# Rows of an expert block between the next block's columns, layer 0's keys ahead of the experts' sum, values of two tiles together

## The chip, the cores and the metric
One Trainium2 chip, eight cores, one program on each. Core c computes element c of the batch of eight, and no core waits for another. The time is that of the slowest core, in device microseconds. A core has TensorE (PE, matmuls), VectorE (DVE), ScalarE (ACT) and GpSimd (POOL), and SyncE (SP), which here only issues transfers. Each runs its own list of instructions in the order written; semaphores tie the lists together.

## The reference, cut to what matters
The input is x of shape (8, 2048, 1024). Two layers, each `x = x + attention(ln(x)) * silu(ffn(ln(x)))`:
```
xn = layernorm(x)                       # layer 0
s  = gqa_rope(xn)                       # 16 query heads, 4 key/value heads of 64, no mask, then Wo
g  = silu(moe(xn))                      # 16 experts of 512, the best 4 of a token, and a shared expert of 1024
x  = x + s * g
xn = layernorm(x)                       # layer 1
s  = causal_mha(xn)                     # 16 heads of 64, with biases
g  = silu(swiglu(xn))                   # hidden size 3072, int weights over 127
x  = x + s * g
```
In the experts, a token's row goes through `silu(x@gate) * (x@up) @ down` of its four experts, and the four results are summed with its weights. (In the code attention comes first in each layer; the kernel does the feed-forward part first, since both read xn.)

## The kernel before, in words
The order of the work on each engine is written out by hand; there is no planner. Stages follow each other: norm and router of layer 0, the shared expert, the experts in 47 blocks, the experts' sum (`t_combine`), layer 0's attention, then norm, feed-forward and attention of layer 1.

**An expert block** (b of 47) is 256 gathered token rows of one expert. POOL gathers the rows (`g_x`, two transfers on `m_x`) and, where the expert changes, its weights (`g_w`, 3.15 MB on `m_w`, one of three buffers; where it does not change, the transfer's indices are out of bounds and it moves nothing). The weights of block b+1 may go once block b-2 has done its rows: `g.wait_ge(m_d1, NT * (b - 2))` in `g_w`. PE transposes the rows (`t_tr`, 8 matmuls of 128 columns, once for each half j of 128 rows) into banks pb4 and pb5, which DVE (`v_turn`, `m_tv`) and ACT (`s_turn`, `m_ts`) copy out. `t_gu` does four steps ic; each is 8 gate matmuls into pst0 and 8 up matmuls into pst1, 256 columns wide. ACT takes silu, DVE multiplies it by the up columns (`m_h`). `t_dn` does the rows of half j: 4 + 4 matmuls of 512 columns into pb6 and pb7, copied out by ACT and DVE (`m_e0`, `m_e1`) and stored to y_d by SP. The order on PE is: the four steps of `t_gu(b)`, then transpose 0 of b+1, rows 0 of b, transpose 1 of b+1, rows 1 of b.

**The experts' sum** multiplies the shared expert's hidden values by its down weights (l_sd, loaded by SP after the last block) and adds, for each of 16 token tiles, the four stored rows that POOL gathers from y_d (`g_y`), through diagonal matrices that DVE makes.

**Attention** (`t_att`) first makes all keys and values (`t_kv`), with layer 0's keys rotated on the way, a matmul between two DVE steps. Their weights and the cosine table cs are loaded by POOL once the stage before has ended (`g_att`). Then 32 units of work qi, each a pair of heads with 512 queries, follow each other, called a head here; each has 16 tiles of 128 keys (kc) in layer 0 and 4, 8, 12 or 16 in layer 1. A tile has two score matmuls side by side, of 64 rows each (`t_scores`, L758 and L760, into pst0 or pst1), one exponential of 128 x 1024 by ACT (L929), and four value matmuls of 64 output columns (`t_av`, L783, L784, L787, L788). PE's step i: wait for exponential i, scores of tile i+2, perhaps a batch of units, values of tile i-1. Units are single 128 x 128 x 512 matmuls of the next queries (L711), of their rotation (L719, layer 0) or of the output projection of a quarter earlier (L731); the table in `units` says at which kc four (or five) of them are done.

Of the kernel before, what the change touches and what calls it, by code (L numbers as in the profile page):

```python
# [16 lines left out]
T = 2048  # L17
# [22 lines left out]
def build_program():  # L40
# [33 lines left out]
    cs2 = dt("cs2", [128, 2 * T], F32, kind="ExternalInput").ap()  # L74
# [57 lines left out]
    with (  # L132
# [57 lines left out]
        class Att:  # L190


            def __init__(self, L):
# [11 lines left out]
                o = 0  # L205
                self.kfm = o
                o += self.nkv * T
                self.vtm = o
                o += 16 * self.vwid
                self.q = [o, o + TC, o + 2 * TC]  # L210
                o += 3 * TC
                self.qt = o
                self.bvb = o
                o += TC if L == 0 else 1024
                self.pt = [o + 2 * TC * i for i in range(4)]
                o += 8 * TC
                self.sh = o
                self.oall = [o, o + NHC * TC]
                o += 2 * NHC * TC
                self.wqb = [o, o + 1024]  # L220
                self.wo_sb = o + 2048
                o += 2048 + 8192
                self.ones = o
                o += 64
                self.cs = self.cm = o
                o += 2 * T if L == 0 else 256
                assert o <= A16
# [112 lines left out]
        def g_experts(g):  # L340
# [30 lines left out]
        def g_att(g, a):  # L371
            L = a.L
            ffn_done(g, L)
            norm_done(g, L)
# [11 lines left out]
            g.dma_start(out=a16t[:, a.sh:a.sh + NHC * a.vwid], in_=a.wv).then_inc(c_vw[L], 16)  # L386
            for qi in range(32):
                qc, p = qi // 8, qi % 8
                if qi < 2:
                    g.wait_ge(c_kmm[L], 4 * (a.nkv - 1 + qi))  # L390
                else:
                    g.wait_ge(c_qmm[L], qi - 1)
                g.dma_start(out=a16t[:, a.wqb[p % 2]:a.wqb[p % 2] + 1024],  # L393
                            in_=a.wq[p]).then_inc(c_qw[L][p % 2], 16)
                if qi == 1:
                    g.dma_start(out=a16t[:, a.wo_sb:a.wo_sb + 8192].rearrange("r (p c) -> r p c", c=1024),
                                in_=a.wo.rearrange("p r c -> r p c")).then_inc(c_wo[L], 16)
# [7 lines left out]
        def _(g):  # L405
# [3 lines left out]
            g_ffn(g)  # L409
            g_att(g, atts[1])  # L410
# [147 lines left out]
        def t_gu(t, b):  # L558
            w = w_buf[(b + 2) % 3]
# [3 lines left out]
            for ic in range(4):  # L563
# [13 lines left out]
                i.then_inc(m_u, 1)  # L577

# [40 lines left out]
        def t_experts(t):  # L619
# [54 lines left out]
        def t_kv(t, a):  # L674
# [17 lines left out]
            for tt in range(16):  # L692
                for hf in range(a.nhalf):
# [3 lines left out]
                    for hc in range(NHC):  # L697
                        w0 = a.sh + hc * a.vwid + hf * 512
# [91 lines left out]
        def t_att(t, a):  # L790
# [3 lines left out]
            t_kv(t, a)  # L794
# [12 lines left out]
            for i in range(ntile):  # L807
# [7 lines left out]
                if i:  # L815
                    t_av(t, a, i - 1)
            t_av(t, a, ntile - 1)
# [52 lines left out]

        def s_experts(s):
# [10 lines left out]
            for b in range(NB):  # L882
# [7 lines left out]
                for j in range(NT):  # L890
                    if b + 1 < NB:
                        s_turn(s, b + 1, j)
                    s.wait_ge(m_d0, NT * b + j + 1)
                    if b:
                        s.wait_ge(m_yd[j], 16 * b)
                    s.activation(y_sb[j][:, 0:512], pb6[:, :], AF.Identity).then_inc(m_e0, 1)
# [238 lines left out]

        def v_experts(v):
            for j in range(NT):
                v_turn(v, 0, j)
            for b in range(NB):
# [9 lines left out]
                for j in range(NT):  # L1149
                    if b + 1 < NB:  # L1150
                        v_turn(v, b + 1, j)
                    v.wait_ge(m_d1, NT * b + j + 1)
                    if b:
# [129 lines left out]
        def v_att(v, a):  # L1283
# [3 lines left out]
            v_kv(v, a)  # L1287
# [152 lines left out]
```

## Time and profile before
| | |
|---|---|
| median of three runs | 2778.88 us (2701.87 to 2836.91) |
| profiled execution | 2697.98 us, span 2696.4 us on the slowest core (5) |
| spans of the eight cores | 2675.6 to 2696.4 us, granted clock 0.968 to 0.973 |
| PE busy | 2433.2 us, 90% of the span |
| PE weight loads | 1140.6 us, 42% |
| DVE busy | 1088.2 us, 40% |
| ACT busy | 1146.1 us, 43% |
| POOL busy | 339.6 us, 13% |
| the chain that ended last | PE 82%, DVE 6%, DMA 5%, issue 3%, ACT 2% |

The span runs from the first to the last instruction of the profiled core. Busy time of PE is modelled from pipelined matmuls, so a busy PE may still have slack between starts; starts are what to compare. "Issue" is time in which an engine waited for nothing that the profile shows. The stages by time: norm, router and shared expert to 231 us, experts to 787, the sum from 799 to 896, keys and values from 907 to 956, layer 0's attention from 967 to 1538, layer 1's attention from 2256 to 2662.

### The profile page before, as it was taken

The page shows a single profiled execution, that of the slowest core. Times are in us where ns is not written, and L with a number is a line of the kernel's source. Part 1 is how long each engine was busy: PE and PEld are TensorE (multiplying, and loading weights), DVE is VectorE, ACT ScalarE, POOL GpSimd, SP SyncE. Part 2 cuts the span into 40 slices and gives each one's busy share as a digit, 9 for nine tenths or more (in the row PEclk, how much of TensorE's full clock was granted, in tenths as well). Part 3 has the DMA queues.
Part 4 walks back from the last instruction along what each step waited for, and adds up shares of the span by engine and source line. Part 5 has one row for each costly group of instructions (what it writes and reads, how often), then busy time and mean ns, then how long its engine had stood idle before and what let it go on. Part 6 is the DMA issues. An engine that isn't in the chain of part 4 may idle for free.

```text
span 2696.4 us, 43645 instructions; the slowest of 8 cores (2675.6 to 2696.4 us)
## 1 busy us (share of the span) xinstructions
PE 2433.2 (90%) x15178; PEld 1140.6 (42%) x15178; DVE 1088.2 (40%) x1714; ACT 1146.1 (43%) x1536; POOL 339.6 (13%) x428
## 2 busy tenths in 40 slices
PE   1897999999979689999999848999999898999997
PEld 1445777777754232222222223444444343333332
DVE  4782333333321344445545461110210045775445
ACT  3422333333321059888888641111111002567773
POOL 0232222222226100000000001110110000000000
PEclk9998999999989899999999968999999999999999
DMA  7117546544555300011111054210220120121112
GB/s 223 36 48 243 195 137 231 181 127 147 178 176 170 118 18 20 20 41 48 45 47 44 32 172 164 74 60 1 77 73 24 40 90 24 48 71 48 50 38 79
DMA packets 68912, 246.48 MB, mean 91 GB/s; under 512 B 13728, under 2 KB 13760, under 8 KB 65760
## 3 DMA queue, kind: packets, MB, share of 16 engines
q0 software_dynamic: 35152, 151.93, 17.7%
q1 hardware_dynamic: 33552, 91.77, 10.3%
q8 instruction: 132, 2.16, 0.3%
q14 instruction: 76, 0.62, 0.1%
HBM read 290.56 MB, written 45.61 MB: 125 GB/s over the span
## 4 chain that ended last, share of the span: by engine, by line
PE 82%; DVE 6%; DMA 5%; issue 3%; ACT 2%; DVEq 2%; POOL 1%; another core or an unknown queue 0%; ACTq 0%; SPq 0%; POOLq 0%
PE pb L783 9%; PE pst L758 9%; PE pb L591 6%; PE pb L662 6%; PE pb L787 6%; PE pst L645 6%; PE pst L649 6%; PE pst L569 6%; PE pst L575 6%; PE pb L711 4%; PE pb L731 4%; PE pb L699 3%; PE pst L683 2%; DMA a32t<-x_in 1%; PE pst L522 1%
## 5 line engine op out<-in xcount | busy, mean ns | idle before, releaser
L929 ACT ACTIVATE a16t<-pst 128x1024 bf16<-128x1024 f32 (+1 forms) x832 | 755.5, 981 | 212.7 <-PE pst L760 144.3
L783 PE MATMUL pb<-a16t 128*64 128x512 bf16 (+1 forms) x832 | 325.5, 391 | 1.8 <-DVE a16t L1247 1.8
L784 PE MATMUL pb<-a16t 128*64 128x512 bf16 (+1 forms) x832 | 325.6, 391 | 0.0
L758 PE MATMUL pst<-a16t 64*128 64x512 bf16 (+1 forms) x832 | 309.9, 373 | 12.6 <-ACT a16t L929 11.9
L760 PE MATMUL pst<-a16t 64*128 64x512 bf16 (+1 forms) x832 | 311.9, 375 | 0.0
L788 PE MATMUL pb<-a16t 128*64 128x512 bf16 (+1 forms) x832 | 306.8, 369 | 0.0
L787 PE MATMUL pb<-a16t 128*64 128x512 bf16 (+1 forms) x832 | 305.5, 367 | 0.8 <-DVE a32t L1248 0.8
L1254 DVE RECIPROCAL a32t<-a32t 128x512 f32<-128x512 f32 x64 | 214.6, 3353 | 6.2 <-issue 0.4
L758 PEld LDWEIGHTS pst<-a16t 64*128 64x128 bf16 x832 | 76.9, 92 | 328.0 <-issue 326.4
L1176 DVE TENSOR_TENSOR a16t<-a32t,pst 128x512 bf16<-128x512 f32 x96 | 66.0, 688 | 362.0 <-PE pst L649 362.0
L645 PE MATMUL pst<-xn_sb,a16t 128*128 128x512 bf16 x768 | 183.1, 382 | 9.5 <-DMA a16t<-l_u 9.5
L783 PEld LDWEIGHTS pb<-a16t 128*64 128x64 bf16 x832 | 88.3, 106 | 223.5 <-issue 214.9
L649 PE MATMUL pst<-xn_sb,a16t 128*128 128x512 bf16 x768 | 182.4, 381 | 0.0
L1247 DVE CAST a16t<-pb 128x512 bf16<-128x512 f32 x64 | 44.2, 690 | 341.5 <-PE pb L788 341.5
L888 ACT ACTIVATE a32t<-pst 128x256 f32<-128x256 f32 x188 | 71.9, 383 | 249.8 <-PE pst L569 238.4
L1147 DVE TENSOR_TENSOR a16t<-a32t,pst 128x256 bf16<-128x256 f32 x188 | 79.2, 421 | 241.7 <-PE pst L575 157.0
L909 ACT ACTIVATE a32t<-pst 128x512 f32<-128x512 f32 x96 | 57.3, 597 | 270.9 <-PE pst L645 270.8
L662 PE MATMUL pb<-a16t 128*128 128x512 bf16 x768 | 166.1, 379 | 2.1 <-DVE a16t L1176 2.1
L393 POOL DMA_DIRECT2D a16t<-l_wq x64 | 34.4, 538 | 914.1 <-PE pb L711 861.6
L711 PE MATMUL pb<-xn_sb,a16t 128*128 128x512 bf16 x512 | 133.4, 385 | 13.0 <-DVE a16t L1236 8.8
L731 PE MATMUL pb<-a16t 128*128 128x512 bf16 x512 | 131.1, 390 | 15.1 <-DVE a16t L1256 15.1
L569 PE MATMUL pst<-a16t 128*128 128x256 bf16 x992 | 128.5, 273 | 1.4 <-DVE a16t L1147 1.4
(161 smaller groups left out, 3584.4 us busy)
## 6 DMA issues: line engine op xcount, KB each, us to landing
y_d<-g_sb SPq DMA_DIRECT2D x94, 256.0 KB
a32t<-x_in SPq DMA_DIRECT2D x32, 512.0 KB, 4.7
a16t<-l_wq POOLq DMA_DIRECT2D x64, 256.0 KB, 3.0
a32t<-x_res SPq DMA_DIRECT2D x32, 512.0 KB, 4.1
a16t<-l_g POOLq DMA_DIRECT2D x48, 256.0 KB, 3.0
a16t<-l_u POOLq DMA_DIRECT2D x48, 256.0 KB, 3.1
x_res<-a32t SPq DMA_DIRECT2D x16, 512.0 KB, 4.9
out<-a32t SPq DMA_DIRECT2D x16, 512.0 KB, 4.9
```

What stands on the lines that cost most here:

```text
L569: i = t.matmul(pb[n % 2][:, 0:SB], w[:, hc * 512 + ic * 128:hc * 512 + ic * 128 + 128], a16t[:, x0:x0 + SB], start=(hc == 0), stop=(hc == ...
L645: i = t.matmul(pb[tcc], a16t[:, f_ogb[wp] + hc * 128:f_ogb[wp] + (hc + 1) * 128], xn(hc, t0, TC), start=(hc == 0), stop=(hc == NHC - 1))
L649: i = t.matmul(pb[2 + tcc], a16t[:, f_oub[wp] + hc * 128:f_oub[wp] + (hc + 1) * 128], xn(hc, t0, TC), start=(hc == 0), stop=(hc == NHC - 1))
L662: i = t.matmul(pb[4 + n % 4], a16t[:, h0:h0 + 128], a16t[:, w0:w0 + 512], start=(ic == 0), stop=(ic == NIC1 - 1))
L711: i = t.matmul(pb6[:, :], a16t[:, a.wqb[wp] + hc * 128:a.wqb[wp] + (hc + 1) * 128], xn(hc, qi // 8 * TC, TC), start=(hc == 0), stop=(hc == ...
L758: t.matmul(ps[:, f:512], a16t[0:64, k0:k0 + 128], a16t[0:64, q0 + f:q0 + TC], start=True, stop=not diag)
L760: m = t.matmul(ps[:, 512 + f:1024], a16t[64:128, k0:k0 + 128], a16t[64:128, q0 + f:q0 + TC], start=True, stop=not diag)
L783: t.matmul(pb4[0:64, f:TC], a16t[:, v0:v0 + 64], pa, start=st, stop=sp)
L784: t.matmul(pb4[64:128, f:TC], a16t[:, v0 + 64:v0 + 128], pc, start=st, stop=sp)
L787: t.matmul(pb5[0:64, f:TC], one, pa, start=st, stop=sp)
L788: t.matmul(pb5[64:128, f:TC], one, pc, start=st, stop=sp).then_inc(c_av[L], 1)
L929: s.activation(a16t[:, pt:pt + 2 * TC].rearrange("p (h w) -> p h w", w=TC)[:, :, f:TC], pst[i % 2][:, 0:1024].rearrange("p (h w) -> p h w" ...
```

## The change
Four edits, all in the order and in addresses; the arithmetic is the same, but that cs2 is rounded to bf16 on the host and no longer by the transfer.

1. The rows of block b-1 are done after steps 0 and 1 of `t_gu(b)`, the transposes of b+1 after steps 2 and 3; ACT and DVE follow in the same order.
2. Layer 0's keys and values (`t_kv`, `v_kv`) stand before `t_combine`; their loads (`g_kv`) wait for the last block's rows (`m_d1`), and the first two query weights are loaded after three tiles of `g_y`. Layer 0's buffers get addresses that are free by then. Layer 1 keeps its order.
3. In both attentions the values of tiles i-1 and i are done together, in odd steps.
4. The batches of units move to even steps.

On PE, a block's end and the next one's start; pb4 and pb5 hold transposes, pst0 gate and pst1 up columns, pb6 and pb7 rows. Before:
```order
L569 MATMUL pst0<-a16t 128x256 [waits m_h]
L569 MATMUL pst0<-a16t 128x256 x7
L575 MATMUL pst1<-a16t 128x256 x8
L553 MATMUL pb4<-cst16,a16t 128x128 [waits m_x0,m_tv,m_ts]
L553 MATMUL pb4<-cst16,a16t 128x128 x3
L553 MATMUL pb5<-cst16,a16t 128x128 x4
L591 MATMUL pb6<-a16t 128x512 [waits m_h,m_e0]
L591 MATMUL pb6<-a16t 128x512 x3
L591 MATMUL pb7<-a16t 128x512 [waits m_e1]
L591 MATMUL pb7<-a16t 128x512 x3
```
Now:
```order
L597 MATMUL pst0<-a16t 128x256 [waits m_h]
L597 MATMUL pst0<-a16t 128x256 x7
L603 MATMUL pst1<-a16t 128x256 x8
L580 MATMUL pb4<-cst16,a16t 128x128 [waits m_tv,m_ts]
L580 MATMUL pb4<-cst16,a16t 128x128 x3
L580 MATMUL pb5<-cst16,a16t 128x128 x4
L597 MATMUL pst0<-a16t 128x256 [waits m_tv,m_ts,m_w1,m_h]
L597 MATMUL pst0<-a16t 128x256 x7
L603 MATMUL pst1<-a16t 128x256 x8
L623 MATMUL pb6<-a16t 128x512 [waits m_h,m_e0]
L623 MATMUL pb6<-a16t 128x512 x3
```
The rows moved behind the first pair of column groups of the next block, and a transpose now stands directly before the next block's first gate matmul, which waits for its copies.

On POOL, the transfers after the last block, now (before, the gathers of y_d followed the last gather of xn_d directly):
```order
L331 DMA a16t<-xn_d,idx 128x1024
L389 DMA a16t<-cs 128x4096 [waits m_d1]
L399 DMA a16t<-l_wk 128x1024 x2
L401 DMA a16t<-l_wv 128x2048
L345 DMA a16t<-y_d,idx 128x1024 [waits m_yd0,m_yd1]
L345 DMA a16t<-y_d,idx 128x1024 x11
L411 DMA a16t<-l_wq 128x1024 [waits c_kmm0] x2
L345 DMA a16t<-y_d,idx 128x1024 [waits e_dn]
L345 DMA a16t<-y_d,idx 128x1024 x3
```
The key and value loads moved ahead of the gathers, and two query loads stand between the third and the fourth tile's.

On PE, layer 0's attention, now: two tiles' scores, then two tiles' values (before, a tile's four value matmuls followed each pair of scores):
```order
L795 MATMUL pst0<-a16t 128x512 [waits c_exp0]
L797 MATMUL pst0<-a16t 128x512
L795 MATMUL pst1<-a16t 128x512 [waits c_exp0]
L797 MATMUL pst1<-a16t 128x512
L820 MATMUL pb4<-a16t 64x512 [waits c_exp0]
L821 MATMUL pb4<-a16t 64x512
L824 MATMUL pb5<-a16t 64x512
L825 MATMUL pb5<-a16t 64x512
L820 MATMUL pb4<-a16t 64x512 [waits c_exp0]
L821 MATMUL pb4<-a16t 64x512
L824 MATMUL pb5<-a16t 64x512
L825 MATMUL pb5<-a16t 64x512
```
The scores of the odd tile moved ahead of the even tile's values, and keep their wait for an exponential.

The diff, cut to its core:
```diff
-    cs2 = dt("cs2", [128, 2 * T], F32, kind="ExternalInput").ap()
+    cs2 = dt("cs2", [128, 2 * T], BF16, kind="ExternalInput").ap()
...
                 n = self.nkc[qi // 8]
                 if n == 4:
-                    batch = {1: (0, 4), 3: (4, 8)}
+                    batch = {0: (0, 4), 2: (4, 8)}
                 elif n == 8:
-                    batch = {1: (0, 4), 3: (4, 8), 5: (9, 13), 7: (13, 17)}
+                    batch = {0: (0, 4), 2: (4, 8), 4: (9, 13), 6: (13, 17)}
                 elif n == 12:
-                    batch = {1: (0, 4), 4: (4, 8), 7: (9, 13), 10: (13, 17)}
+                    batch = {0: (0, 4), 4: (4, 8), 6: (9, 13), 10: (13, 17)}
                 elif self.L:
-                    batch = {1: (0, 4), 5: (4, 8), 9: (9, 13), 13: (13, 17)}
+                    batch = {0: (0, 4), 4: (4, 8), 8: (9, 13), 12: (13, 17)}
                 else:
-                    batch = {1: (0, 4), 4: (4, 8), 9: (8, 13), 13: (13, 17)}
+                    batch = {0: (0, 4), 4: (4, 8), 10: (8, 13), 14: (13, 17)}
...
+            g_kv(g, atts[0])
             for tt in range(16):
                 g_y(g, tt)
+                if tt == 2:
+                    g_wq(g, atts[0], 0)
+                    g_wq(g, atts[0], 1)
...
+        def g_kv(g, a):
+
+            L = a.L
             if L == 0:
+                g.wait_ge(m_d1, NT * NB)
                 g.dma_start(out=a16t[:, a.cs:a.cs + 2 * T], in_=cs2[:, :]).then_inc(c_tab[L], 16)
             else:
+                ffn_done(g, L)
+                norm_done(g, L)
...
         def t_gu(t, b):
...
                 i.then_inc(m_u, 1)
+                if ic < 2 and b:
+                    t_dn(t, b - 1, ic)
+                if ic >= 2 and b + 1 < NB:
+                    t_tr(t, b + 1, ic - 2)
...
             for b in range(NB):
                 t_gu(t, b)
-                for j in range(NT):
-                    if b + 1 < NB:
-                        t_tr(t, b + 1, j)
-                    t_dn(t, b, j)
+            for j in range(NT):
+                t_dn(t, NB - 1, j)
+
+            t.wait_ge(m_h, 4 * NB)
+            t.wait_ge(m_e0, NT * NB)
+            t.wait_ge(m_e1, NT * NB)
+            t_kv(t, atts[0])
+            t.wait_ge(c_krope, 8)
+            t.wait_ge(c_vev[0], 16)
             t_combine(t)
...
                 for u in range(u0, u1):
                     t_unit(t, a, qi, u)
-                if i:
+
+                if i % 2:
                     t_av(t, a, i - 1)
-            t_av(t, a, ntile - 1)
+                    t_av(t, a, i)
...
-                for j in range(NT):
-                    if b + 1 < NB:
-                        v_turn(v, b + 1, j)
-                    v.wait_ge(m_d1, NT * b + j + 1)
-                    if b:
-                        v.wait_ge(m_yd[j], 16 * b)
-                    v.tensor_copy(y_sb[j][:, 512:1024], pb7[:, :]).then_inc(m_e1, 1)
+                    if ic < 2 and b:
+                        v_row(v, b - 1, ic)
+                    if ic >= 2 and b + 1 < NB:
+                        v_turn(v, b + 1, ic - 2)
+            for j in range(NT):
+                v_row(v, NB - 1, j)
             for tt in range(16):
+                if tt == 2:
+                    v_kv(v, atts[0])
```

## Rows read from the trace of the kernel before
**Rows 1.** Busy times by stretch (span, then us (instructions) of PE, PEld, DVE, ACT, POOL; clock).
```profile
231.00:787.30 556.30, 533.87 (x4428) 401.10 (x4425) 199.27 (x370) 181.34 (x370) 127.29 (x132) 1.00 0.52 176
...
967.10:1538.40 571.30, 567.62 (x3528) 164.80 (x3530) 275.67 (x291) 482.71 (x512) 15.05 (x28) 0.99 0.11 35
```

**Rows 2.** Timeline of a block's end: start, us, engine, line, operation, [idle before, releaser].
```profile
506.17 0.61 PE L553 MATMUL pb<-cst,a16t 128*128 128x128 bf16 x8
506.51 0.42 DVE L1147 TENSOR_TENSOR a16t<-a32t,pst 128x256 bf16<-128x256 f32 x1 [0.64 <-PE pst L575]
...
506.88 0.69 DVE L1133 CAST a16t<-pb 128x512 bf16<-128x512 f32 x1
...
507.18 1.89 PE L591 MATMUL pb<-a16t 128*128 128x512 bf16 x8 [0.40 <-DVE a16t L1147]
```

**Rows 3.** The chain of waits, one transpose group (start, us, what).
```profile
497.16 0.45 PE pb L553 x8
```

**Rows 4.** Timeline of the first block.
```profile
217.57 1.01 PE L553 MATMUL pb<-cst,a16t 128*128 128x128 bf16 x8 [1.05 <-DVE a16t L1133]
...
219.74 1.86 PE L569 MATMUL pst<-a16t,g_sb 128*128 128x256 bf16 x8 [1.16 <-DVE a16t L1133]
...
230.57 0.61 PE L553 MATMUL pb<-cst,a16t 128*128 128x128 bf16 x8 [1.99 <-DMA a16t<-xn_d,idx]
```

**Rows 5.** Timeline of POOL, one issue of expert weights.
```profile
367.83 1.00 POOL L308 DMA_INDIRECT a16t<-l_wx,idx  x1 [8.46 <-PE pb L591]
```

**Rows 6.** Busy times by microsecond; the last three are clock, DMA share, GB/s.
```profile
371.00:372.00 1.00, 1.00 (x12) 0.90 (x10) 0.38 (x1) 0.00 (x0) 0.26 (x1) 1.00 0.87 369
...
379.00:380.00 1.00, 1.00 (x12) 0.90 (x10) 0.69 (x1) 0.00 (x0) 0.11 (x1) 1.00 0.97 361
```

**Rows 7.** The page's DMA queues: the one of POOL.
```profile
q0 software_dynamic: 35152, 151.93, 17.7%
```

**Rows 8.** The chain of waits from the experts' end to the values.
```profile
785.11 2.02 PE pb L591 x8
...
799.16 3.57 PE pst L609 x8
...
804.04 1.73 PE pst L609 x8
...
894.95 0.88 PE pb L616 x4
...
897.81 9.44 DMA a16t<-l_wk
907.38 6.24 PE pst L683 x16
...
939.93 15.77 PE pb L699 x128
```

**Rows 9.** Timeline of layer 0's attention, two tiles and a batch.
```profile
1208.01 0.39 PE L758 MATMUL pst<-a16t 64*128 64x512 bf16 x1
...
1208.33 0.40 PE L783 MATMUL pb<-a16t 128*64 128x512 bf16 x1
...
1208.89 0.38 PE L758 MATMUL pst<-a16t 64*128 64x512 bf16 x1
...
1209.21 1.04 PE L731 MATMUL pb<-a16t 128*128 128x512 bf16 x4
...
1210.18 0.40 PE L783 MATMUL pb<-a16t 128*64 128x512 bf16 x1
...
1210.74 0.39 PE L758 MATMUL pst<-a16t 64*128 64x512 bf16 x1
...
1211.29 3.77 ACT L929 ACTIVATE a16t<-pst 128x1024 bf16<-128x1024 f32 x4 [0.70 <-PE pst L760]
```

**Rows 10.** Timeline of DVE in layer 1, heads of four tiles.
```profile
2277.24 0.75 DVE L1236 TENSOR_SCALAR a16t<-pb,cst 128x512 bf16<-128x512 f32 x1 [0.23 <-PE pst L765]
...
2283.62 0.75 DVE L1236 TENSOR_SCALAR a16t<-pb,cst 128x512 bf16<-128x512 f32 x1 [0.23 <-PE pst L765]
```

More of the change, by code:

```diff
@@ L204, in __init__ @@
                 self.xdst = x_res if L == 0 else out_t
[L205 to L227, printed above, removed]
+                if L == 0:
+                    self.vtm, self.kfm = 8192, 40960
+                    self.wqb = [57344, 45056]
+                    self.qt, self.ones, self.cs = 47104, 47616, 47744
+                    self.wv_sb, self.q = 51840, [53888, 54400, 54912]
+                    self.pt = [2 * TC * i for i in range(4)]
+                    self.oall = [12288, 12288 + NHC * TC]
+                    self.wo_sb = 24576
+                else:
+                    o = 0
+                    self.kfm = o
+                    o += self.nkv * T
+                    self.vtm = o
+                    o += 16 * self.vwid
+                    self.q = [o, o + TC, o + 2 * TC]
+                    o += 3 * TC
+                    self.bvb = o
+                    o += 1024
+                    self.pt = [o + 2 * TC * i for i in range(4)]
+                    o += 8 * TC
+                    self.wv_sb = o
+                    self.oall = [o, o + NHC * TC]
+                    o += 2 * NHC * TC
+                    self.wqb = [o, o + 1024]
+                    self.wo_sb = o + 2048
+                    o += 2048 + 8192
+                    self.ones = o
+                    o += 64
+                    self.cm = o
+                    o += 256
+                    assert o <= A16
                 self.ysum, self.rcf, self.rt = 0, TC, 2 * TC
@@ L385, in g_att, with g_wq @@
                             in_=a.wk[c]).then_inc(c_kw[L][c % 2], 16)
[L386 to L397, printed above, removed]
+            g.dma_start(out=a16t[:, a.wv_sb:a.wv_sb + NHC * a.vwid], in_=a.wv).then_inc(c_vw[L], 16)
+        def g_wq(g, a, qi):
+            L = a.L
+            p = qi % 8
+            if qi < 2:
+                g.wait_ge(c_kmm[L], 4 * (a.nkv - 1 + qi))
+            else:
+                g.wait_ge(c_qmm[L], qi - 1)
+            g.dma_start(out=a16t[:, a.wqb[p % 2]:a.wqb[p % 2] + 1024],
+                        in_=a.wq[p]).then_inc(c_qw[L][p % 2], 16)
+        def g_att(g, a):
+            L = a.L
+            ffn_done(g, L)
+            if L == 1:
+                g_wq(g, a, 0)
+                g_wq(g, a, 1)
+            g.dma_start(out=a16t[:, a.wo_sb:a.wo_sb + 8192].rearrange("r (p c) -> r p c", c=1024),
+                        in_=a.wo.rearrange("p r c -> r p c")).then_inc(c_wo[L], 16)
+            for qi in range(2, 32):
+                g_wq(g, a, qi)
         def g_end(g):
@@ L409, in _ @@
             g_ffn(g)
+            g_kv(g, atts[1])
             g_att(g, atts[1])
@@ L1134, in v_turn, with v_row @@
                           pb4[:, :].rearrange("p (h t) -> p h t", t=128)).then_inc(m_tv, 1)
+        def v_row(v, b, j):
+            v.wait_ge(m_d1, NT * b + j + 1)
+            if b:
+                v.wait_ge(m_yd[j], 16 * b)
+            v.tensor_copy(y_sb[j][:, 512:1024], pb7[:, :]).then_inc(m_e1, 1)
         def v_experts(v):
@@ L1148, in v_experts @@
                                     pb[2 + n % 2][:, 0:SB], ALU.mult).then_inc(m_h, 1)
-                for j in range(NT):
-                    if b + 1 < NB:
-                        v_turn(v, b + 1, j)
-                    v.wait_ge(m_d1, NT * b + j + 1)
-                    if b:
-                        v.wait_ge(m_yd[j], 16 * b)
-                    v.tensor_copy(y_sb[j][:, 512:1024], pb7[:, :]).then_inc(m_e1, 1)
+                    if ic < 2 and b:
+                        v_row(v, b - 1, ic)
+                    if ic >= 2 and b + 1 < NB:
+                        v_turn(v, b + 1, ic - 2)
+            for j in range(NT):
+                v_row(v, NB - 1, j)
             for tt in range(16):
+                if tt == 2:
+                    v_kv(v, atts[0])
                 if tt >= 2:
```

25 lines of the change are left out of this document (14 added, 11 removed).

## The prediction
> **What bounds the kernel now.** I read the stretches by stage first [rows 1]. TensorE (PE) is busy 534 of 556 us in the experts and 568 of 571 in layer 0's attention, where ScalarE (ACT) is busy 483. Then the chain of waits: PE is idle in two holes of some 12 us on either side of the experts' sum [rows 8]. So an order on PE decides, except where PE must wait for the exponentials. Last I read the timelines of a block and a head, which repeat. Outside the four stages below the programs do the same.
>
> **Experts: 46 times +0.64 us, the largest term.** A block before costs about 11.9 us. On PE it is 8 groups of 8 gate or up matmuls, two transposes (L553) and two row groups (L591). At the end of the columns [rows 2]: the transpose starts at 506.17, and the rows only at 507.18, held until DVE's last product (506.51, 0.42 long) is in. A transpose that nothing holds takes 0.45 [rows 3], so 1.01 - 0.45 = 0.56 us is waiting. Rows between the next block's columns remove this wait: the last product is long ready when they start.
>
> But in the new order the second transpose is the last thing before the next block's first gate matmul, which waits for both halves to be copied out (m_tv, m_ts). Before, 1.7 us of rows stood between them. DVE must first do the product of the last up columns, then the copy. In rows 2 that very pair follows a transpose: transpose 506.17, product 506.51, DVE copy 506.88 to 507.57. A product's end releases PE 0.25 us later (506.93 to 507.18). So PE goes on at 507.57 + 0.25 - 506.17 = 1.65 us after the transpose's start, 1.20 of them idle. The same bare sequence stands once in the trace: the second transpose of block 0 at 217.57 with columns at 219.74, "1.16 <-DVE" idle, its transposes still at about half speed [rows 4]. Net 1.20 - 0.56 = +0.64 a block, 46 blocks: **+29 us** (by 1.16 it would be +28).
>
> Two smaller terms. In block 0 PE waits until 230.57 for the second block's gathered rows [rows 4]; the last 1.75 us of columns now stand behind that wait and no longer before it: +1.8. And the gather of block b+1 has less time. It is issued behind the weights of b+1, which wait for the rows of block b-2; these now end in the middle of block b-1. From there to the first transpose of b+1 in the new order: the rest of the block (12.5 - 6.9) and three pairs of columns and two row groups (3 x 1.75 + 2 x 1.72 = 8.7) are 14.3 us, 13.4 from POOL's issue 0.9 later. Before it was some 20. A weight load issued at 367.83 keeps the DMA engines at 360 GB/s and more from 371 to 380 [rows 5, 6], so the gather behind it lands 12.2 to 14 us after issue. The wait is 0 to 0.6 us; about 15 blocks load anew (of the software queue's 151.93 MB [rows 7] the transfers of known size take some 95; the rest is 18 loads of 3.15 MB, three of them ahead of the loop). I take 0.3: +5. The bounds are 0, and 3 us each, if other traffic is in the way.
> By the Trainium skill's "DMA: Bandwidth & Descriptors", Anatomy of one DMA, a transfer takes 2.0 us plus its bytes over 436 GB/s; 3.15 MB and 0.5 MB then make an estimated 10.4 us and this term 0.
> Copies and row evacuations change only their place on ACT and DVE; both are under 40% busy there [rows 1], and their queues have the same order as PE's, so nothing stands ahead of what it waits for. The y writes are still a block apart. SP's queue is unchanged. Sum **+36**.
>
> **Layer 0's keys and values ahead of the sum.** Before [rows 8]: rows end about 787.1, the sum starts at 799.16 when its weights l_sd are in (12.05 idle); it ends at 895.8; the keys wait for wk until 907.38 (11.6); keys to 939.93, values to 955.7. After: the key loads (cs, half as many bytes to read; two wk; wv) go out with l_sd, so PE waits about as long as wk did behind cs, 9.4 us, plus 1 for company: 10.5. Then keys and values as before, 48.3 us, mostly at DVE's pace in the rotations; the sum; and from its end to the query the evacuation, 1.2. The y gathers are issued behind the key loads, and are covered by 48 us. The sum starts behind work and no longer behind a hole: its first eight matmuls took 3.57 us against 1.73 of the third eight, twice the time, as at half the clock, so -1.8. POOL's two query loads now stand ahead of the fourth tile's gather, behind the keys' end, which comes before the sum anyway. The output weights load under the first heads. Net: -12.05 - 11.6 - 1.8 + 10.5 + 1.2 = **-14**. Bounds: -5 (all loads in one crowd, 20 us) and -20.
>
> **Attention.** Call S the two score matmuls of a tile, A its four value matmuls, U a batch of four others. Starts in the trace [rows 9]: S to A 0.32, A to S 0.56, so a plain tile takes 0.88 or a little less; S to U 0.33, U to A 0.97. 512 columns at 2.4 GHz are 0.213 us: S is one such time (its two matmuls run side by side), A two, U four. What is over, 0.11, 0.13, 0.12 and 0.12, is the change of kind. Two plain tiles: S A S A, 1.75; S S A A has two changes fewer, 1.51. With a batch: S U A S A 2.72, S U S A A 2.60.
> The Trainium skill's "TensorEngine Tiling (Array Packing)", Key Properties, says that changing the tiling mode drains TensorE, which fits the direction; "TensorE: Matmul & The Clock Gate", Single matmul latency, has a constant of 166 ns warm. At an estimated 0.17 a change the terms of layer 1 would be near 30 us and not 19.
>
> But an exponential takes 0.94 (four in 3.77 [rows 9]), 1.88 a pair, more than 1.51: plain pairs now wait for ACT, and a pair's second S may go only when the exponential before it is over. S start to exponential start is 0.55 (1210.74 to 1211.29); its end to PE I estimate at 0.1 to 0.2, from the 0.25 of a DVE product in rows 2. From the last S before, at 0: next S 1.30; its partner 0.55 + 0.94 + 0.1 to 0.2 = 1.59 to 1.69; next S 2.9 to 3.0; batch; its partner 4.17 to 4.27. Before 4.47. A batch pair with two plain ones ends at 6.4 to 6.5 against 6.21, slower; two batch pairs running gain 0.12. A layer 0 head has batches at pairs 0, 2, 5, 7: 2 x (0.18 to 0.28) - (0.2 to 0.3) + 0.12 = 0.2 to 0.5. 24 heads: -5 to -12, I take **-8**. The first 8 have two batches only and are nearer to ACT's own 16 x 0.94 = 15.0: 0.
> Layer 1: heads of 4 tiles come 6.38 us apart with DVE idle for 0.23 before this operation [rows 10], so it is DVE's pace: 0. Heads of 8 have a batch in each pair: 4 x 0.12 x 8 = 4. Heads of 12: 4 x 0.12 + 2 x 0.24, x 8 = 8. Heads of 16 alternate: 4 x (0.18 to 0.28) x 8 = 6 to 9. Together **-19**; bounds -8 and -28. The waits for the evacuated banks are covered by the batch that is moved to the head's first tile.
>
> **The whole:** 36 - 14 - 8 - 19 = -5. The profiled execution took 2697.98 us (span 2696.4), so **2693**. The median of the three times shown, 2778.88, is 3% above that execution; less 5 it is 2774.
>
> **Rivals.**
> (a) Slower: the gathered rows come late. The place is the first transpose of block b+1, inside the columns of b; it decides from a landing later than 13.4 us behind the weights' issue. At block 0 PE waited for a gather, until 230.57 [rows 4]. At 3 us for each of 15 loads +40 more: 2733. Against it: the load of rows 6 keeps its pace until 380. 0.12.
> (b) The wait at the next block's first gate is not there, for instance because the copies are done before the product: the experts give -25 and the whole -66: 2632, 2.4% faster. The 1.16 us of rows 4 speak against it. 0.08.
> (c) The exponentials pace the paired tiles so fully that both attentions give nothing: +22, 2720. The 83% load of ACT speaks for it, the batches' 2.6 to 2.7 us of PE against 1.88 of ACT against it. 0.12.
> (d) The change does not do what it says at the keys: the key loads crowd with l_sd and the y writes, and the holes only move; +9, 2707. 0.08.
> The forecast, 2666 to 2720, has 0.60.
>
> **Numbers.** 2% (about what a measurement of this kernel tells from no change) is 54 us: faster takes (b) and a tail, 0.09; slower a heavy (a), 0.06; within 0.85. The range is 2655 to 2774: the forecast's own, (a), (c) and (d), and up to where the shown median less the gain lies.
>
> **What would show it.** Idle of PE before the gate columns of L597, on DVE's copy, 46 times about 1.2 us, and a block of 12.5 us; no wait at the rows; one hole of 10 to 11 us between rows and keys and none before the sum; PE waits on ACT in both attentions, of tens of us in sum, and layer 0's attention shorter by about 8 of its 571 us. A block of 11.4 us would refute the main term, landing times of the gathers the third; unchanged attentions the last.

## The result and the profile after

The changed kernel is slower: 2841.34 us median of ten runs (2784.21 to 3089.25), the kernel before 2736.96 (ten runs, 2699.73 to 3034.98). The ratio is **1.036, interval 1.030 to 1.042**, where 2693 us had been forecast within 2655 to 2774. Its profiled execution took 2831.72 us. Executions are fast or slow, the slow ones at a lower granted clock on one die: ratios and intervals are of fast ones alone, medians of all, and the profiled one counts as slow (four fast ones took 2695 to 2733 us on cores 0 to 3 and 2747 to 2814 on cores 4 to 7). Cores 4 to 7 are longer than cores 0 to 3 either way, so the spans of the cores come first.

Spans of the changed kernel: core, us from its first to its last instruction, mean clock.
```profile
core 1: 2695.6 us, clock 0.974
core 3: 2710.3 us, clock 0.970
core 5: 2778.9 us, clock 0.961
core 7: 2830.2 us, clock 0.955
```
Before, the eight spans were 2675.6 to 2696.4 us. Cores 0 to 3 are 11 to 23 us longer than before, cores 4 to 7 73 to 139 us. Where that lies is read from PE's waits.

Waits of PE, changed kernel, core 1 (waiting operation, what it waited for: us in sum, times, longest).
```profile
PE pst L597 <- DVE a16t L1178: 60.6, 46, 2.3
PE pst L795 <- ACT a16t L974: 33.0, 64, 2.3
...
PE pb L580 <- DMA a16t<-xn_d,idx: 13.8, 5, 7.5
```
The same, core 5.
```profile
PE pst L597 <- DVE a16t L1178: 115.3, 47, 3.0
```
The wait at the next block's first gate group is there, 46 times, as foretold; on core 1 it is 1.32 us each, on core 5 2.45. The wait at the rows of [rows 2] (now L623) is gone. Of the 13.8 us at the transposes (L580), 11.3 are two waits around the first block (7.5 before 214.7 us, 3.8 before 229.8); the kernel before waits 12.4 us for gathers on core 1, in 4 waits, 8.7 of them in front of the first block.

A block's end in the changed kernel, core 1.
```profile
505.40 0.94 POOL L331 DMA_INDIRECT a16t<-xn_d,idx  x1 [0.27 <-issue]
...
506.61 0.95 POOL L331 DMA_INDIRECT a16t<-xn_d,idx  x1 [0.27 <-issue]
...
507.04 0.61 PE L580 MATMUL pb<-cst,a16t 128*128 128x128 bf16 x8
507.38 0.42 DVE L1199 TENSOR_TENSOR a16t<-a32t,pst 128x256 bf16<-128x256 f32 x1 [1.12 <-PE pst L603]
...
507.86 0.69 DVE L1178 CAST a16t<-pb 128x512 bf16<-128x512 f32 x1
509.01 1.03 PE L597 MATMUL pst<-a16t 128*128 128x256 bf16 x8 [1.36 <-DVE a16t L1178]
```
The product follows the transpose as in [rows 2], but the copy's end (508.55) releases the gate group 0.46 us later, where I had put 0.25 from the product in [rows 2]. Here the copy also starts 0.48 us after the product, so it is 1.97 us from the transpose's start; in most blocks it starts 0.37 after it, as in [rows 2], and the whole is 1.87, not 1.65.

The same place on core 7, one of the longest cases.
```profile
494.44 1.00 POOL L317 DMA_INDIRECT a16t<-l_wx,idx  x1 [10.98 <-PE pb L623]
...
495.61 1.04 PE L597 MATMUL pst<-a16t 128*128 128x256 bf16 x8
495.71 0.95 POOL L331 DMA_INDIRECT a16t<-xn_d,idx  x1 [0.27 <-issue]
...
496.49 1.04 PE L603 MATMUL pst<-a16t 128*128 128x256 bf16 x8
496.93 0.95 POOL L331 DMA_INDIRECT a16t<-xn_d,idx  x1 [0.27 <-issue]
497.36 0.61 PE L580 MATMUL pb<-cst,a16t 128*128 128x128 bf16 x8
499.61 0.38 ACT L934 ACTIVATE a32t<-pst 128x256 f32<-128x256 f32 x1 [2.90 <-remote]
499.89 0.59 ACT L906 ACTIVATE a16t<-pb 128x512 bf16<-128x512 f32 x1
500.23 0.42 DVE L1199 TENSOR_TENSOR a16t<-a32t,pst 128x256 bf16<-128x256 f32 x1 [3.42 <-ACT a32t L934]
500.57 0.68 DVE L1178 CAST a16t<-pb 128x512 bf16<-128x512 f32 x1
501.81 1.81 PE L597 MATMUL pst<-a16t,g_sb 128*128 128x256 bf16 x8 [3.84 <-DVE a16t L1178]
```
Here PE starts its groups on time, up columns 0.88 us after the gate group and the transpose 0.87 after those, and yet silu (L934) starts only at 499.61, where it usually starts 1.19 us after its gate group, here that of 495.61. ACT, DVE and the gate group are all late by it. Just ahead stand POOL's two gathers (L331), and 1.27 us ahead of them the issue of weights (L317), which waited for the rows (L623). The gathers follow the weights' issue, the rows now end in the middle of a block, and so all three fall into its last steps. I call the late start the **hold**.

The chain of waits from the experts' end on, core 1, answers [rows 8].
```profile
832.83 0.99 PE pb L623 x4
834.94 7.86 DMA a16t<-l_wk
842.93 5.69 PE pst L720 x16
875.19 15.37 PE pb L736 x128
891.75 1.89 PE pst L641 x8
893.64 0.86 PE pst L648 x4
894.50 1.73 PE pst L641 x8
```
One hole of 9 us between rows and keys (forecast 10.5), 1.2 us and no hole before the sum, and its first eight matmuls at 1.89 us for 3.57.

By stage, from the marks that the releases give (last row group of the experts, first and last exponential of each layer):
```
                            before, cores 1, 5, 7    changed, cores 1, 5, 7   forecast
experts end at              785.2   787.1   785.2    833.8   903.3   953.2    +36
rows' end to 1st exp. (L0)  170.4   181.0   178.9    154.1   167.6   171.1    -14
layer 0's exponentials      569.3   569.2   569.2    567.2   566.3   567.0     -8
layer 1's exponentials      397.1   396.9   397.1    378.4   379.9   378.3    -19
```
So the loss is in the experts: 49 us on core 1, 116 and 168 on cores 5 and 7.

### The profile page after: what moved, and what is told of

The parts are those of the page before. It is cut to its first block, busy times and chain, and to the rows that moved or that the text cites. A ratio compares the mean times of both kernels' runs of the same rounds, so it can differ in the third digit from the quotient of the medians.

```text
span 2830.2 us, 43651 instructions; the slowest of 8 cores (2695.6 to 2830.2 us)
## 1 busy us (share of the span) xinstructions
PE 2430.8 (86%) x15178; PEld 1190.8 (42%) x15178; DVE 1089.8 (39%) x1714; ACT 1164.3 (41%) x1536; POOL 340.1 (12%) x428
## 4 chain that ended last, share of the span: by engine, by line
PE 73%; DVE 7%; issue 6%; ACT 5%; DMA 4%; another core or an unknown queue 3%; DVEq 2%; POOL 1%; ACTq 0%; SPq 0%; POOLq 0%
PE pst L795 8%; PE pb L820 6%; PE pb L623 6%; PE pb L699 6%; PE pst L682 6%; PE pst L603 6%; PE pst L686 6%; PE pst L597 5%; PE pb L824 5%; PE pb L748 4%; PE pb L768 4%; ACT a16t L974 3%; PE pb L736 2%; PE pst L720 2%
## 5 line engine op out<-in xcount | busy, mean ns | idle before, releaser
L974 ACT ACTIVATE a16t<-pst 128x1024 bf16<-128x1024 f32 (+1 forms) x832 | 775.1, 975 | 172.3 <-PE pst L797 103.9
L820 PE MATMUL pb<-a16t 128*64 128x512 bf16 (+1 forms) x832 | 314.4, 380 | 0.4 <-DVE a16t L1300 0.4
L821 PE MATMUL pb<-a16t 128*64 128x512 bf16 (+1 forms) x832 | 314.5, 380 | 0.0
L824 PE MATMUL pb<-a16t 128*64 128x512 bf16 (+1 forms) x832 | 302.6, 368 | 0.4 <-DVE a32t L1301 0.4
L825 PE MATMUL pb<-a16t 128*64 128x512 bf16 (+1 forms) x832 | 302.7, 368 | 0.0
L1199 DVE TENSOR_TENSOR a16t<-a32t,pst 128x256 bf16<-128x256 f32 x188 | 79.2, 421 | 379.7 <-PE pst L603 281.0
L934 ACT ACTIVATE a32t<-pst 128x256 f32<-128x256 f32 x188 | 72.0, 383 | 309.4 <-PE pst L597 237.2
L597 PEld LDWEIGHTS pst<-a16t 128*128 128x128 bf16 x992 | 94.6, 99 | 123.3 <-issue 99.3
```

The lines of the kernel that those rows point to most:

```text
L597: i = t.matmul(pb[n % 2][:, 0:SB], w[:, hc * 512 + ic * 128:hc * 512 + ic * 128 + 128], a16t[:, x0:x0 + SB], start=(hc == 0), stop=(hc == ...
L820: t.matmul(pb4[0:64, f:TC], a16t[:, v0:v0 + 64], pa, start=st, stop=sp)
L821: t.matmul(pb4[64:128, f:TC], a16t[:, v0 + 64:v0 + 128], pc, start=st, stop=sp)
L824: t.matmul(pb5[0:64, f:TC], one, pa, start=st, stop=sp)
L825: t.matmul(pb5[64:128, f:TC], one, pc, start=st, stop=sp).then_inc(c_av[L], 1)
L974: s.activation(a16t[:, pt:pt + 2 * TC].rearrange("p (h w) -> p h w", w=TC)[:, :, f:TC], pst[i % 2][:, 0:1024].rearrange("p (h w) -> p h w" ...
```

## Experiments: each part alone
The change taken apart into the kernel before with one part each. The times of a set are from one chip; no kernel is compared over sets but by its cores' spans.

**a_experts**, the experts' order alone. The order is a list of tokens that PE, ACT and DVE walk alike: c a step, d rows of b-1, D rows of b, t a transpose of b+1.
```diff
-        EORD = 'c0 c1 c2 c3 t0 D0 t1 D1'.split()
+        EORD = 'c0 d0 c1 d1 c2 t0 c3 t1'.split()
```


> The kernel before with the experts' new order alone (rows of b-1 after steps 0 and 1 of block b, transposes of b+1 after steps 2 and 3); keys, sum and attentions as before. Theory E: all of the loss is made here. On cores 0 to 3 the new wait before the next block's first gate group (1.36 us where I had 1.20) and a few late gathers cost 40 to 60 us against before; on cores 4 to 7 the same order makes the blocks 14 to 16 us long, so 110 to 200 us more. The run would be 2820 to 2900 us, ratio 1.04 to 1.07. Rival K: the long blocks of cores 4 to 7 come from another part of the change (addresses, loads, the attention's pairs), and this kernel is 2735 to 2755 us on all cores alike, ratio 1.015 to 1.02.

2854.95 us median (2822.07 to 2890.58; before 2719.41). The medians of the two groups of four cores:
```profile
die 0 (median of its cores): 2732.8 us, clock 0.969
die 1 (median of its cores): 2807.0 us, clock 0.965
```
Against medians of 2685.6 and 2687.6 us in the first profile before, +47 and +119: all of the loss, and both parts of it, are in this edit. K falls.

**a_keys**, keys ahead of the sum alone (edit 2 of the change on the kernel before).

> The kernel before with layer 0's keys and values ahead of the experts' sum and nothing else. The prediction's term is -14 us on every core (bounds -5 and -20): about 2686 us against 2700, ratio 0.993 to 0.998. Theory E expects that and cores 4 to 7 as long as cores 0 to 3. Rival K expects cores 4 to 7 longer than cores 0 to 3 by tens of us already in the experts.

2709.09 us median, ratio 0.997, interval 0.991 to 1.002, which cannot tell -14 from 0. The stage can: from the experts' end to the first exponential 155.3, 153.7, 157.3 us on cores 0 to 2, for 174.9, 170.4 and 167.4. The mean is -16 on cores 0 to 3 and -11 on cores 4 to 7, -13 over all eight.

**a_att**, values of two tiles and units at even steps, alone.

> The kernel before with values of two tiles together and the batches of units at even steps, in both attentions, and nothing else. The prediction's terms are -8 and -19: about 2673 us against 2700, ratio 0.985 to 0.993, with PE waits on the exponentials of tens of us. By its rival (c) the exponentials pace the pairs and the ratio is 1.00.

2719.49 us median, 2674.09 the lowest (before 2719.41 and 2692.97). Layer 1 took 378 to 380 us for 397, as forecast; layer 0 566.4 to 567.1 for 569.0, a quarter of the forecast. In layer 1 each term came as forecast: by heads of 4, 8, 12 and 16 tiles core 1 took 49.1, 84.1, 109.0 and 138.8 us for 49.3, 87.0, 117.3 and 144.6, so 0, -3, -8 and -6 for 0, -4, -8 and -6 to -9. In layer 0 the last 24 heads gained 3.7 us where 8 had been put, and the first 8 took 0.8 more.

**a_keysatt**, both.

> Keys ahead of the sum and pairs of tiles together, with the experts in the order of the kernel before: the change without its first edit. If the parts add up, -14 -8 -19 = -41 us: about 2659 us, ratio 0.983 to 0.988. If the experts' edit alone carries the loss, no core is longer than the kernel before's; if ratio is 1.0 or above, the parts work against each other.

The profiled run's cores 0 to 3 had spans of 2642 to 2648 us, 40 less than before: there the parts add. Cores 4 to 7 had 2646 to 2674, 16 to 37 less, so the lowest run is 2675.81, not the expected 2659.

## Experiments: the experts' block
The hold was now measured over all blocks: how much later DVE's product (L1199) starts after its up columns than the usual 1.21 us, median of those that are due 0.8 to 3.4 us after the first of the two gathers:
```
core          0     1     2     3     4     5     6     7
before      0.41  0.22  0.00  0.00  0.52  0.68  0.45  0.62
change      0.00  0.00  0.00  0.00  1.23  1.38  1.72  2.05
a_experts   0.00  0.00  0.00  0.00  1.24  1.38  1.14  1.33
b_gx        0.00  0.00  0.00  0.00  0.00  0.00  0.00  0.00
```
It is in the kernel before too. There the first gather goes 2.3 us into the block, in step 1, and the double banks of gate and up columns hide most of it.

Kernel before, core 7.
```profile
403.47 0.95 POOL L322 DMA_INDIRECT a16t<-xn_d,idx  x1 [0.27 <-issue]
...
404.36 1.04 PE L569 MATMUL pst<-a16t,g_sb 128*128 128x256 bf16 x8
404.69 0.95 POOL L322 DMA_INDIRECT a16t<-xn_d,idx  x1 [0.27 <-issue]
...
405.24 1.04 PE L575 MATMUL pst<-a16t,g_sb 128*128 128x256 bf16 x8
406.11 1.04 PE L569 MATMUL pst<-a16t,g_sb 128*128 128x256 bf16 x8
406.71 0.38 ACT L888 ACTIVATE a32t<-pst 128x256 f32<-128x256 f32 x1 [2.52 <-PE pst L569]
406.98 1.04 PE L575 MATMUL pst<-a16t,g_sb 128*128 128x256 bf16 x8
```
Silu of the gate group of 404.36 starts 2.35 us after it for the usual 1.19, and PE goes on every 0.87 us all the same.

**b_gx**: the gathers issued ahead of the weights.
```diff
             for b in range(2, NB):
                 g_x(g, b)
-                if b + 1 < NB:
-                    g_w(g, b + 1)
+                if b > 2:
+                    g_w(g, b)
```


> The experts' new order alone, with one more edit on POOL: the gather of block b is issued ahead of the weights of b and no longer behind them, so it goes out once the transposes of b-2 are done, at a block boundary, and not in the middle of the columns. Theory H (held releases): in the experts' new order POOL issues its two gathers always in step 3, and on cores 4 to 7 what PE releases between 0.8 and 3.2 us after the first of them reaches ACT and DVE 0.6 to 1.3 us late, which there delays the copies that the next block waits for. Away from step 3 the hold costs little: cores 4 to 7 come down from 2791 to 2822 us to within 15 us of cores 0 to 3, at 2735 to 2750. Rival P (a property of the die, as its clock): cores 4 to 7 stay 60 us or more above cores 0 to 3. The wait before the next block's first gate group stays about 1.3 us a block in either case; late gathers go.

2738.39 us median, ratio 1.013, interval 1.009 to 1.018.
```profile
die 0 (median of its cores): 2720.2 us, clock 0.972
die 1 (median of its cores): 2733.4 us, clock 0.970
```
The hold is gone from the table, and with it 74 us on cores 4 to 7 (61 to 85 a core); P falls. The waits for gathers past the first block are gone too: 8.2 to 13.3 us in a_experts on cores 0 to 3; the median span of these cores is 13 us lower in b_gx. But a hold does not go just because nothing is due in its time. One block of b_gx, core 7:
```profile
509.09 0.94 POOL L324 DMA_INDIRECT a16t<-xn_d,idx  x1 [3.29 <-PE pb L555]
...
511.68 0.42 DVE L1194 TENSOR_TENSOR a16t<-a32t,pst 128x256 bf16<-128x256 f32 x1 [2.55 <-PE pst L577]
```
In over 40 of the blocks the product was due some 2.6 us after the first gather, and silu 1.7 us, both inside the time of theory H's hold, and both came on time. In b_gx the gathers no longer follow the weights' issue by 1.27 us (4.29 us lie between them) and PE has just run dry when they go; which of the two ends the hold, no run separates. What is left is the wait for the copies, on core 7 as on core 1.
```profile
PE pst L567 <- DVE a16t L1163: 59.3, 46, 1.6
```
That is core 7: 1.29 us a block. On cores 0 to 3 the experts' stage is 39 us longer than before, 46 x 0.85, and a steady block takes 12.75 us for 11.91. That is the forecast's 0.64 and the 0.21 by which the release was under-sized.

**b_half**: transpose 1 between gate and up columns of step 3.
```diff
-        EORD = 'c0 d0 c1 d1 c2 t0 c3 t1'.split()
+        EORD = 'c0 d0 c1 d1 c2 t0 g3 t1 u3'.split()
```


> The experts' new order alone, with the second transpose one column group earlier, between the gate and the up columns of step 3. Theory W (the wait for the copies at the next gate is the loss on cores 0 to 3): 0.87 us more cover, so the wait falls from about 1.3 to 0.4 us a block, 46 times, -35 to -40 us less a wait of the second transpose for the copies of the first, some 0.5 us a block (-23 us): cores 0 to 3 at 2700 to 2720 against 2732. Theory H: the held releases of cores 4 to 7 still hit transposes and copies, so these stay above 2760. A rival to W, that the loss is late gathers, expects no gain.

Cores 0 to 3 at 2704.5 to 2720.6 us, as W says: on core 1 the wait on DVE's copies is gone from the gate, with some 0.4 us a block left there and 0.2 at the transposes. Cores 4 to 7 stay held: 2749 to 2837 us in the profile and 2754 to 2780 in the lowest run (2781.26), most of them above the 2760 expected. 2851.19 us median.

**b_cover**: both copies covered by a step.
```diff
-        EORD = 'c0 d0 c1 d1 c2 t0 c3 t1'.split()
+        EORD = 'c0 d0 c1 d1 t0 c2 t1 c3'.split()
```


> The kernel before with another order in the experts alone: rows of b-1 after steps 0 and 1, transpose 0 of b+1 after step 1 (behind the rows), transpose 1 after step 2, then step 3. Both copies are covered by a step of 1.75 us, and the rows wait for nothing. Theory W: the 0.56 us of waiting goes and no wait comes, so cores 0 to 3 are 0.5 to 0.56 x 46 = 23 to 26 us under the kernel before (2684): about 2660. The transposes need their gathered rows 4 us earlier, so late gathers give back 0 to 20 us of it. Theory H: on cores 4 to 7 the hold falls on step 2, transpose 1 and step 3; some 0 to 1 us a block is exposed, 2665 to 2710.

A miss: ratio 1.026, interval 1.019 to 1.033. Waits of PE on core 5:
```profile
PE pb L555 <- DMA a16t<-xn_d,idx: 43.4, 10, 6.3
PE pb L611 <- DVE a16t L1194: 18.8, 34, 0.9
```
The wait at the gate is gone, but the earlier transposes now wait 43 us for gathered rows that are issued behind weights, where I had allowed 20, and held products are late for the rows. Cores 0 to 3 ran at a clock of 0.89 in the profile; in the three lowest runs they took 2702 to 2725 us, where about 2660 and 0 to 20 more were expected.

**b_cover_gx**: the same, with b_gx's edit.

> As b_cover, with the gathers issued ahead of the weights, so that none is late. Theory W: cores 0 to 3 about 2660 us. Theory H: the gathers now go out behind transpose 1 of b-2, in step 3 and step 0 of the next block, where gate and up banks are double: cores 4 to 7 within 15 us of cores 0 to 3, the run at 2665 to 2680, ratio 0.985 to 0.995.

```profile
die 0 (median of its cores): 2665.9 us, clock 0.970
die 1 (median of its cores): 2673.5 us, clock 0.970
```
The experts end at 764 us in the mean of the cores for 784, and all cores are within 16 us. On core 7 a product due 3.0 us after the first gather is still 0.7 us late, where gate and up banks are double. Lowest run 2678.26 (before 2698.52), median 2848.68 of five. Neither edit alone beats the kernel before (1.013 and 1.026), both together do. b_gx's edit in the order of the kernel before was not run.

**d_third**: is it each gather that holds? A third one per block, in the experts' new order.
```diff
                                      ).then_inc(m_x[b % 2], 16)
+            if b >= 2:
+                g.wait_ge(m_xx[b % 2], 16 * (b // 2))
+            x0 = o_xt[b % 2] + 2048
+            g.indirect_dma_start(a16t[:, x0:x0 + 1024], None, xn_d[:, :],
+                                 bass.IndirectOffsetOnAxis(ap=idx[:, c:c + 1], axis=0),
+                                 ).then_inc(m_xx[b % 2], 16)
```


> The experts' new order alone, with a third gather per block behind the two (the second one's rows again, into memory that nothing reads; 256 KB more a block). Theory I (each gather holds PE's releases for a time on the held die): on the four cores of the held die the hold goes on to about 4.6 us after the first gather instead of 3.2, the copies of the second transpose and with them the next block come later still, and the experts' stage is 45 to 70 us longer than in the experts' order alone (where rows ended at 906 to 916 us on the held cores); on the four free cores, where no hold shows, it is 0 to 10 us longer (rows ended at 827 to 842). Rival J (the hold comes from something else at this place of the block, not from the gathers): all eight cores change alike, by 0 to 10 us.

In this set and the one before, it was cores 0 to 3 that were held (in c_pairs the table's row is 0.54, 0.69, 0.44, 0.61 and four times 0.00). Core 1:
```profile
512.90 0.95 POOL L324 DMA_INDIRECT a16t<-xn_d,idx  x1 [0.27 <-issue]
...
514.12 0.95 POOL L324 DMA_INDIRECT a16t<-xn_d,idx  x1 [0.27 <-issue]
...
515.33 0.95 POOL L330 DMA_INDIRECT a16t<-xn_d,idx  x1 [0.27 <-issue]
516.98 0.42 DVE L1202 TENSOR_TENSOR a16t<-a32t,pst 128x256 bf16<-128x256 f32 x1 [3.19 <-remote]
```
The product comes 4.08 us after the first gather. Medians of the hold on cores 0 to 3: 2.02, 2.28, 1.14 and 2.71 us; on cores 4 to 7 0.19, 0.19, 0.00, 0.00 (the 0.19 at a clock of 0.81). The held cores' experts ended at 990 to 1037 us for 887 to 916, but their clock was 0.80 to 0.83 up to 500 us and 0.90 to 0.92 from there to 780, and cores 4 and 5, not held, ended at 941 and 947 at 0.81; so the stage's time does not give the size. The wait at the gate does: 148 to 168 us in sum on the held cores for 109 to 123 on those of a_experts, and 59 on the four free cores, at either clock, for 59. That is some 40 us where 45 to 70 were forecast for the stage. The free cores 6 and 7 ended at 834 to 837, unchanged. I stands: a further gather lengthens the hold, three cores out of four by the table; J falls.

**c_change_gx**: the whole change with b_gx's edit.

> The whole change with the one edit on POOL: gathers issued ahead of the weights. Theory H and the wait at the next gate (W) together: the held releases and the late gathers go, the 1.3 us wait at each block stays. Parts: +34 (b_gx on cores 0 to 3), -40: cores at 2675 to 2700, all eight alike, the run 2685 to 2705, ratio 0.995 to 1.003, where the change itself stood at 1.036. If the loss of the change had another cause beside these, cores 4 to 7 stay above 2730.

Ratio 1.001, interval 0.996 to 1.006, cores 2684 to 2703 us. As expected. With one pair of lines moved on POOL the change is no longer slower; the wait at the gate still eats what keys and attention give.

## Experiments: the attention, and the whole

**c_pairs**: values of two tiles, units as before.
```diff
-                if i:
+                if i % 2:
                     t_av(t, a, i - 1)
-            t_av(t, a, ntile - 1)
+                    t_av(t, a, i)
```


> The kernel before with values of two tiles together, the batches of units at their old steps. From the first to the last exponential: layer 0 took 569 us before and 567 with the change's attention, layer 1 397 and 378. If the pairs alone give it, layer 0 is 566 to 568 and layer 1 378 to 382; if the batches' place matters (an odd step then has scores, units, and two tiles' values in one run, an even one nothing but scores), layer 0 is 570 or more.

Layer 0 took 598.5 us, layer 1 396 to 398: the pairs alone give nothing and cost layer 0 29 us. The gain needs the units' new place; that place without the pairs was not run. With units in an odd step the next scores came 2.49 us after the last (1214.24 to 1216.73, core 1), while the two exponentials take 1.88.

**c_spread**: eight small batches in layer 0.
```diff
-                    batch = {0: (0, 4), 4: (4, 8), 10: (8, 13), 14: (13, 17)}
+                    batch = {0: (0, 2), 2: (2, 4), 4: (4, 6), 6: (6, 8),
+                             8: (8, 11), 10: (11, 13), 12: (13, 15), 14: (15, 17)}
```


> The attention's pairs with layer 0's units in eight batches of two or three instead of four of four or five, one in every pair. Theory S (plain pairs wait for the exponentials, which is where 6 of the 8 us forecast for layer 0 went): a pair with two units takes PE 1.51 + 0.43 + 0.24 = 2.18 us, more than the two exponentials' 1.88, so the waits on ACT of some 24 us fall under 5 and a head takes 17.4 us for 17.7: layer 0 at 557 to 562 us from the first to the last exponential. Rival: the pairs' gain is eaten by something else (the changes of kind cost more than 0.12 us): 567 or more.

558.5 to 559.4 us on all cores. PE's waits on ACT in this stage, a_att and c_spread, core 1:
```profile
PE pst L774 <- ACT a16t L956: 23.9, 51, 2.1
```
```profile
PE pst L775 <- ACT a16t L957: 10.0, 27, 2.3
```
S stands, with 10 us of waiting left where I had said under 5. A plain pair of a_att shows the term that was wrong.
```profile
1205.62 0.37 PE L774 MATMUL pst<-a16t 64*128 64x512 bf16 x1
1205.75 2.85 ACT L956 ACTIVATE a16t<-pst 128x1024 bf16<-128x1024 f32 x3 [0.28 <-PE pst L776]
...
1206.92 0.39 PE L774 MATMUL pst<-a16t 64*128 64x512 bf16 x1
...
1207.84 0.37 PE L774 MATMUL pst<-a16t 64*128 64x512 bf16 x1 [0.52 <-ACT a16t L956]
```
The scores of 1205.62 are the pair's second, but the exponential that starts at 1205.75 is the first one's. Theirs starts at 1206.69 and ends at 1207.63, and only 0.21 after that the bank is free: 2.22 us, where the prediction has 1.59 to 1.69.

**c_best**: b_cover_gx's experts, and the change's keys and attention.

> The experts of b_cover_gx (rows after steps 0 and 1, transposes after steps 1 and 2, gathers issued ahead of the weights) with the keys ahead of the sum and the attention's pairs of the change. If the parts add: -18 us for the experts on cores 0 to 3, -40 for the rest, cores at 2620 to 2645, the run 2630 to 2645, ratio 0.975 to 0.982. If theory H is right, no core is more than 20 us above another. A rival, that cores 4 to 7 are held up whatever the order once the kernel is denser, expects them 50 us or more above.

Ratio **0.988**, interval 0.981 to 0.994, short of the expected 0.975 to 0.982; lowest run 2650.06. Spans 2622 to 2649 us, medians of the dies 2639.6 and 2631.1: 26 us between the outermost cores, for 20 by H and 50 or more between the dies by its rival.

**d_best2**: with the spread units.

> c_best with layer 0's units in eight batches of two or three, one in every pair of tiles. The parts: layer 0's attention took 559 us from the first to the last exponential in c_spread against 567, so 8 us less than c_best: cores at 2615 to 2642, the run about 2635, ratio 0.972 to 0.985.

Ratio **0.981**, interval 0.969 to 0.993; lowest run 2638.3 for 2700.84, cores 4 to 7 at 2616 to 2627. It is faster than the kernel before, by about 2%, and so than the changed one.

## Why the prediction was wrong

- **Wait at the next block's gate: there, its size off.** 46 waits as forecast. The term was 0.64 a block and measured 0.85 (b_gx), +39 for +29, since the copy's end releases the gate after 0.46 us and not 0.25. b_half and b_cover_gx, which cover the copies, take it away. Rival (b) is refuted.
- **Late gathers: 2.6 to 13.6 us on cores 0 to 3** of the change (mean 9.5), for 0 to 3.8 before (mean 2.2), past the first block: some 7 for the forecast's 5. The waits are of 0.4 to 2.6 us, 3 to 10 a core, where rival (a) had 15 of 3. The mechanism of (a) is there, but not its size. These misses, +10 and +2, and +6 in layer 0 and +2 at the keys, turn the forecast's -5 into +15 a core; cores 0 to 3 are 11 to 23 us longer. Without the hold the time would have been in the range.
- **The step that failed is one that is not in the sum:** "Copies and row evacuations change only their place on ACT and DVE". The place on ACT and DVE was right; that what PE releases there arrives as before was put at nothing. The edit also ties the weights' issue and the gathers behind it to the last steps of a block, and on one die they delay what PE releases. Before, the double banks covered it; in the change nothing does. It cost 61 to 85 us on four cores (a_experts against b_gx), and the slowest core is the time. Neither the forecast nor a rival had it, so 0.06 for slower was too little. It could have been seen: in the trace before, on core 5, products are up to 1.8 us late behind gathers. I read PE's idle time, which shows only what is not hidden.
- **Keys ahead of the sum:** -13 in a_keys and -12 in the change for -14, means of eight cores, with one hole of 9 us, none before the sum, and the sum's start at full speed (-1.7 for -1.8). Right. Rival (d) is refuted.
- **Layer 0's attention:** -2 for -8, under its own lower end of 5. The step that failed is the exponential's start "0.55" after the scores of a pair's second tile: ACT still has the first one's to do. Rival (c) was right for this layer alone.
- **Layer 1's attention:** -18 for -19. Right, by each length of head as well; c_pairs shows that it hangs on the even steps of the units, which the prediction took as a side of the same edit.
- The Trainium skill's "DMA: Bandwidth & Descriptors", Anatomy of one DMA, gave 0 for the late gathers, and the runs some 7 us; the estimate of near 30 us for layer 1 by the 166 ns of "TensorE: Matmul & The Clock Gate" was too high, measured 18.

## What to carry to other kernels
A reordering on one engine moves what hangs on its semaphores on the others: look where POOL's transfers now fall in the block, and what stands there without a second bank. Here an issue of weights and two gathers right behind it, in front of a single-buffered copy, cost 74 us. Of two steps with a copy between them, put a step's worth of columns, and issue the gather that they need ahead of the bulk load it would queue behind. Read in the trace before not only where PE is idle, but how long each release takes to its reader, on every core.

## What the runs showed of the hardware
- On the four cores of one die (4 to 7 on the chips of the a and b runs, 0 to 3 on that of the c and d runs; in the first profile of the kernel before on 0 and 1 too) what PE releases reaches ACT and DVE late where two gathers directly follow an issue of weights. A silu due 1.1 us after the first gather mostly starts at 1.6 to 1.8, one due at 2.4 at 3.1 to 3.5, a product due at 2.0 at 3.3. PE itself doesn't stop. In b_gx, where the gathers stand apart from the weights, there is no hold on any core; in b_cover_gx, with 2.54 us between them, 0.7 us on core 7. POOL's instructions end 2.2 us after the first one's start. The Trainium skill's "Perfetto Trace Analysis", DMA Instruction — SWDGE (GPSIMD), says that such an instruction's end is that of the writing of descriptors and not of the transfer, and the hold outlasts the instructions here. Why one die has it and the other not, and by which path, is open.
- From the end of a DVE result to the first matmul that waited for it are 0.46 us at the gate (PE idle 1.26 to 1.36 us) and 0.25 us at the rows of [rows 2] (idle 0.40). What makes the difference is not shown.
